# Halving the last tile's mix, and the first weights, with eight warm-up matmuls for eleven

**Profiler page.** One profiled execution on the slowest core, in us unless ns is written; L12 is line 12 of the kernel. 1 busy time (PEld: TensorE's weight loads), 2 busy tenths in 40 slices (PEclk: granted clock), 3 DMA queues, 4 the chain that ended last, 5 costly groups with the idle time before them and its releaser, 6 DMA issues.

```text
span 121.2 us, 1784 instructions; the slowest of 8 cores (120.0 to 121.2 us)
## 1 busy us (share of the span) xinstructions
PE 114.5 (94%) x678; PEld 89.0 (73%) x678; DVE 50.0 (41%) x136; ACT 55.7 (46%) x112; POOL 33.2 (27%) x71
## 2 busy tenths in 40 slices
PE   6999999999999999999999999999999999999730
PEld 6978888888889888888888988888758468374100
DVE  0548930000001950000005995884067095197851
ACT  4232663754100586316111024794129848477670
POOL 1000075758000095004400030000024036063970
PEclk9999888888888888888888888888888888888886
DMA  4899999998600000000000000000000004004035
GB/s 101 192 291 326 311 318 307 279 293 201 264 0 5 0 0 0 0 0 3 5 0 0 5 3 0 0 0 0 0 0 0 5 0 151 24 0 173 0 135 211
DMA packets 5960, 10.92 MB, mean 90 GB/s; under 512 B 576, under 2 KB 704, under 8 KB 5952
## 3 DMA queue, kind: packets, MB, share of 16 engines
q1 hardware_dynamic: 5808, 10.55, 29.0%
q10 hardware_dynamic: 144, 0.26, 0.6%
HBM read 8.72 MB, written 2.10 MB: 89 GB/s over the span
## 4 chain that ended last, share of the span: by engine, by line
PE 91%; POOL 4%; DVE 1%; issue 1%; POOLq 1%
PE ring L316 7%; PE gram L294 7%; PE ring L276 7%; PE ring L278 7%; PE ring L277 7%; PE ring L318 7%; PE ring L317 7%; PE ring L385 4%; PE ring L325 4%; PE ring L258 4%; PE ring L260 3%; PE ring L259 3%; PE gram L277 3%; PE ring L377 3%; PE gram L276 3%; PE ring L378 3%
## 5 line engine op out<-in xcount | busy, mean ns | idle before, releaser
L316 PE MATMUL ring<-lang_hi,hT_hi 128*128 128x512 f32 x32 | 14.2, 444 | 0.0
L317 PE MATMUL ring<-lang_lo,hT_hi 128*128 128x512 f32 x32 | 13.9, 433 | 0.0
L318 PE MATMUL ring<-lang_hi,hT_lo 128*128 128x512 f32 x32 | 13.9, 433 | 0.0
L436 ACT ACTIVATE zT<-ring 128x512 f32<-128x512 f32 x12 | 6.7, 599 | 11.8 <-PE ring L278 9.4
L635 DVE TENSOR_TENSOR lang_lo<-ring,lang_hi 128x512 fp32r<-128x512 f32 x4 | 2.7, 682 | 21.8 <-ACT lang_hi L436 21.8
L780 DVE BATCH_NORM_STATS2 st<-ring 128x6 f32<-128x512 f32 x8 | 5.5, 690 | 13.0 <-PE ring L325 13.0
L660 DVE TENSOR_TENSOR D<-gram,small_in 128x256 f32<-128x256 f32 x4 | 1.6, 419 | 22.0 <-PE gram L294 22.0
L940 POOL TENSOR_TENSOR neg_m<-zero_eps,mv 128x1 f32<-128x1 f32 x11 | 2.6, 237 | 27.4 <-DVE mv L788 27.4
L316 PEld LDWEIGHTS ring<-lang_hi,hT_hi 128*128 128x128 f32 x32 | 7.0, 218 | 4.3 <-issue 2.0
L456 ACT ACTIVATE scale_cols<-scale_turned 32x128 f32<-32x128 f32 x16 | 4.9, 306 | 9.8 <-DVE scale_turned L669 9.5
L294 PEld LDWEIGHTS gram<-zT 128*64 128x64 f32 x256 | 8.7, 155 | 0.8 <-issue 0.8
(11 more groups left out here) (106 smaller groups left out, 261.0 us busy)
## 6 DMA issues: line engine op xcount, KB each, us to landing
stage<-xT SPq DMA_DIRECT2D x8, 256.0 KB, 8.1
stage<-x SPq DMA_DIRECT2D x2, 1024.0 KB, 10.0
out<-stage SPq DMA_DIRECT2D x7, 256.0 KB, 2.1
stage<-w_langT SPq DMA_DIRECT2D x4, 256.0 KB, 6.5
stage<-w_gravT SPq DMA_DIRECT2D x4, 256.0 KB, 7.8
stage<-w_v SPq DMA_DIRECT2D x4, 256.0 KB, 6.6
stage<-w_oT SPq DMA_DIRECT2D x4, 256.0 KB, 7.0
bias_b<-bias SPq DMA_DIRECT2D x1, 256.0 KB, 12.4
```

The lines of the kernel that those rows point to most:

```text
L316: pe.matmul(fill_bank(n), hT_hi[b][:, c, sl], M_hi[:, c, :], start=c == 0, stop=False)
L317: pe.matmul(fill_bank(n), hT_hi[b][:, c, sl], M_lo[:, c, :], start=False, stop=False)
L318: last = pe.matmul(fill_bank(n), hT_lo[b][:, c, sl], M_hi[:, c, :], start=False, stop=c == DC - 1)
L436: act.activation(dst, fill_bank(n), ACT.Copy).then_inc(taken, 1)
```

**Starting point.**

| | before |
|---|---|
| time, median of 3 runs (lowest to highest) | 123.03 us (122.86 to 123.1) |
| the profiled execution: its time, its span | 123.0 us, 121.2 us |
| spans of the 8 cores | 120.0 to 121.2 us |
| TensorE matmul busy | 114.5 us (94%) |
| VectorE, ScalarE, GpSimd busy | 50.0, 55.7, 33.2 us |
| chain that ended last | PE 91%, POOL 4%, DVE 1%, issue 1%, POOLq 1% |
| granted clock, 0 to 10.2 us; 11 to 116.2 us | 1.00; 0.81 |
| waits of TensorE | 1.0 us at the start, 0.5 us before the mix of tile 6 |

**Reference program.**

```python
# x: (128 graphs, 64 nodes, 512), adj: (64, 64), all weights 512 x 512, fp32
z_l, z_g, v = h @ W_lang.T, h @ W_grav.T, h @ W_V.T          # per graph
zn  = z_l / max(norm(z_l), eps)
A_l = max(zn @ zn.T, 0) * not_eye
A_g = exp(-max(|z_g - z_g'|^2, 0) / (2 sigma^2)) * not_eye
K   = w * rows_to_one(A_l * adj) + (1 - w) * rows_to_one(A_g * adj)
x   = layernorm(x + (K @ v) @ W_O.T)
x   = layernorm(x + (adj * adj).T @ x + bias)
```

**Patch.** Eight warm-up matmuls run instead of eleven. Chunk 0 of `w_langT` is loaded by two transfers of 256 columns each, cast by two operations, and `first_z` begins with the products of the first half (high and low tokens) before those of the second. The mix of tile 7 is made in two column halves in two banks, each with its own bias seed on ScalarE, its own sums and its own output on VectorE; the first half is stored by SyncE's queue, the second by ScalarE's.

```diff
-WARM_UP = 11
+WARM_UP = 8
+        last_bank = [mix_bank[LAST][:, 0:HALF], ring[0][:, 0:HALF]]
...
-            sp.dma_start(lang_raw[:, 0, :], w_langT[0:PART, :]).then_inc(lang_loaded[0], 16)
+            for h in range(2):
+                sp.dma_start(lang_raw[:, 0, h * half:(h + 1) * half], w_langT[0:PART, h * half:(h + 1) * half])\
+                    .then_inc(lang_loaded_half[h], 16)
...
-            for t in (0, 1, 2, 3, 4, 5, 7):
+            for t in (0, 1, 2, 3, 4, 5):
                 after_out(sp, t)
                 sp.dma_start(out_tile[t], o[t]).then_inc(out_stored, 16)
+            sp.wait_ge(out_half_ready, 1)
+            sp.dma_start(out_tile[LAST][:, 0:HALF], o[LAST][:, 0:HALF]).then_inc(out_stored, 16)
...
+            def mix_last_half(h):
+                t = LAST
+                pe.wait_ge(bias_half_seeded[h], 1)
+                pe.wait_ge(w1_ready, t + 1)
+                pe.wait_ge(h1_ready, t + 1)
+                by_graph(last_bank[h], W1_scaled[:, t, :], o[t][:, h * HALF:(h + 1) * HALF], t, mix_half_filled[h])
...
-                for j in range(DC):
-                    pe.matmul(fill_bank(j), lang_hi[:, 0, column(j)], hT_hi[0][:, 0, :], start=True, stop=False)
-                pe.wait_ge(split_lo, HT0_LO_FIRST)
-                for j in range(DC):
-                    pe.matmul(fill_bank(j), lang_hi[:, 0, column(j)], hT_lo[0][:, 0, :], start=False, stop=False)
+                for h in range(2):
+                    pe.wait_ge(lang_hi_ready, h + 1)
+                    for j in (2 * h, 2 * h + 1):
+                        pe.matmul(fill_bank(j), lang_hi[:, 0, column(j)], hT_hi[0][:, 0, :], start=True, stop=False)
+                    pe.wait_ge(split_lo, HT0_LO_FIRST)
+                    for j in (2 * h, 2 * h + 1):
+                        pe.matmul(fill_bank(j), lang_hi[:, 0, column(j)], hT_lo[0][:, 0, :], start=False, stop=False)
...
+            def store_last_half():
+                act.wait_ge(out_half_ready, 2)
+                act.dma_start(out_tile[LAST][:, HALF:], o[LAST][:, HALF:]).then_inc(out_stored, 16)
...
-            lang_high(0)
+            lang_high_part(0)
             split(hT_raw0, hT_hi[0], hT_lo[0], 0, HT0_HI[0])
+            lang_high_part(1)
             lang_low(0)
...
-            mix_sums(7)
-            mean_variance(1, 7)
+            mix_sums_half(0)
+            mix_sums_half(1)
+            mean_variance_halves()
             guard_last()
-            out_tile_norm(7)
+            out_half_norm(0)
+            out_half_norm(1)
```

More of the change, by code:

```diff
@@ L16 @@
 QUADRANTS = PART // SQUARE
-WARM_UP = 11
+WARM_UP = 8
 SMALL_COLS = 2 * NODES + 2
+HALF = DIM // 2
+LAST = TILES - 1
 EPS = 1e-8
@@ L25 @@
 Y_FILL = M_FILL + DC
-OUT_ON_DVE = (0, 1, 2, 3, 7)
-OUT_ON_ACT = tuple(t for t in range(TILES) if t not in OUT_ON_DVE)
+OUT_ON_DVE = (0, 1, 2, 3)
+OUT_ON_ACT = tuple(t for t in range(LAST) if t not in OUT_ON_DVE)
 LANG_STEPS = "DIAG SQ SQ_MAX POSITIVE TURNED ROWS COLS DEG DEG_MAX DEG_INV FACTOR SCALED".split()
@@ L101, in build @@
         shift = sb("shift", [PART, TILES])
+        st_last = sb("st_last", [PART, 2, 6])
         ring = [ctx.enter_context(nc.psum_tensor(f"ring{b}", [PART, BLOCK], fp32)) for b in range(4)]
@@ L120, in bank_before @@
             return earlier[-1]
-        lang_loaded = [sem(f"lang_loaded{c}") for c in range(DC)]
+        lang_loaded_half = [sem(f"lang_loaded_half{h}") for h in range(2)]
+        lang_loaded = [None] + [sem(f"lang_loaded{c}") for c in range(1, DC)]
         hT0_loaded = [sem(f"hT0_loaded{c}") for c in range(DC)]
@@ L167, in build @@
         out_ready_dve = sem("out_ready_dve")
+        bias_half_seeded = [sem(f"bias_half_seeded{h}") for h in range(2)]
+        mix_half_filled = [sem(f"mix_half_filled{h}") for h in range(2)]
+        sums_half = sem("sums_half")
+        out_half_ready = sem("out_half_ready")
         LANG_HT0, GRAV_SPLIT = 2 * DC + 1, 3 * DC
@@ L225, in _ @@
             sp.dma_start(hT_raw0[:, 0, :], xT[0, 0]).then_inc(hT0_loaded[0], 16)
-            sp.dma_start(lang_raw[:, 0, :], w_langT[0:PART, :]).then_inc(lang_loaded[0], 16)
+            half = DIM // 2
+            for h in range(2):
+                sp.dma_start(lang_raw[:, 0, h * half:(h + 1) * half], w_langT[0:PART, h * half:(h + 1) * half])\
+                    .then_inc(lang_loaded_half[h], 16)
             load_grav(0)
@@ L247, in _ @@
             sp.dma_start(x_in[1][:, :, :], x_blk[1]).then_inc(x_loaded[1], 16)
-            for t in (0, 1, 2, 3, 4, 5, 7):
+            for t in (0, 1, 2, 3, 4, 5):
                 after_out(sp, t)
                 sp.dma_start(out_tile[t], o[t]).then_inc(out_stored, 16)
-            sp.wait_ge(out_stored, 16 * TILES)
+            sp.wait_ge(out_half_ready, 1)
+            sp.dma_start(out_tile[LAST][:, 0:HALF], o[LAST][:, 0:HALF]).then_inc(out_stored, 16)
+            sp.wait_ge(out_stored, 16 * (TILES + 1))
         @block.tensor
@@ L349, in column @@
                     return slice(j * PART, (j + 1) * PART)
-                pe.wait_ge(lang_hi_ready, 1)
                 pe.wait_ge(split_hi, HT0_HI[0])
-                for j in range(DC):
-                    pe.matmul(fill_bank(j), lang_hi[:, 0, column(j)], hT_hi[0][:, 0, :], start=True, stop=False)
-                pe.wait_ge(split_lo, HT0_LO_FIRST)
-                for j in range(DC):
-                    pe.matmul(fill_bank(j), lang_hi[:, 0, column(j)], hT_lo[0][:, 0, :], start=False, stop=False)
+                for h in range(2):
[5 more added lines that the diff above has]
+                        pe.matmul(fill_bank(j), lang_hi[:, 0, column(j)], hT_lo[0][:, 0, :], start=False, stop=False)
                 pe.wait_ge(split_lo, LANG_LO_FIRST)
@@ L370, in first_z @@
                 for k in range(1, DC):
-                    pe.wait_ge(lang_hi_ready, k + 1)
+                    pe.wait_ge(lang_hi_ready, k + 2)
                     pe.wait_ge(split_hi, HT0_HI[k])
@@ L424, in _ @@
             mix(6)
-            mix(7)
+            mix_last_half(0)
+            mix_last_half(1)
         @block.scalar
@@ L492, in seed_bias, with seed_bias_half @@
                 act.activation(mix_bank[t], bias_b[:, :], ACT.Copy).then_inc(bias_seeded, 1)
+            def seed_bias_half(h):
+                if h == 0:
+                    after_out(act, LAST - 4)
+                else:
+                    act.wait_ge(taken, Y_FILL + TILES - 1)
+                act.activation(last_bank[h], bias_b[:, h * HALF:(h + 1) * HALF], ACT.Copy).then_inc(bias_half_seeded[h], 1)
             def h1(t):
@@ L603, in _ @@
             seed_bias(6)
-            seed_bias(7)
+            seed_bias_half(0)
+            seed_bias_half(1)
             h1(6)
@@ L612, in _ @@
             store_tile(6)
+            store_last_half()
         @block.vector
@@ L619, in lang_high, with lang_high_part @@
                 dve.tensor_copy(lang_hi[:, c, :], lang_raw[:, c, :]).then_inc(lang_hi_ready, 1)
+            def lang_high_part(h):
+                part = slice(h * DIM // 2, (h + 1) * DIM // 2)
+                dve.wait_ge(lang_loaded_half[h], 16)
+                dve.tensor_copy(lang_hi[:, 0, part], lang_raw[:, 0, part]).then_inc(lang_hi_ready, 1)
             def lang_low(c):
-                dve.wait_ge(lang_hi_ready, c + 1)
+                dve.wait_ge(lang_hi_ready, c + 2)
                 dve.tensor_tensor(lang_lo[:, c, :], lang_raw[:, c, :], lang_hi[:, c, :].bitcast(fp32), ALU.subtract)\
@@ L788, in mean_variance, with mix_sums_half, mean_variance_halves, out_half_norm @@
                 dve.bn_aggr(mv[n][:, t, :], st[n][:, t, :]).then_inc(moments[n], 1)
+            def mix_sums_half(h):
+                dve.wait_ge(mix_half_filled[h], 1)
+                dve.bn_stats(st_last[:, h, :], last_bank[h]).then_inc(sums_half, 1)
+            def mean_variance_halves():
+                dve.wait_ge(sums_half, 2)
+                dve.bn_aggr(mv[1][:, LAST, :], st_last[:, :, :]).then_inc(moments[1], 1)
+            def out_half_norm(h):
+                dve.wait_ge(ln_step[1], TILES)
+                dve.tensor_scalar(o[LAST][:, h * HALF:(h + 1) * HALF], last_bank[h], mv[1][:, LAST, 0:1],
+                                  rstd[1][:, LAST:], ALU.subtract, ALU.mult).then_inc(out_half_ready, 1)
             def guard_last():
```

**After the run.** Change in run time: -0.41%.

The kernel after the change takes 122.34 us (median of 13 runs, 121.52 to 123.55) against 122.86 us before (13 runs, 122.62 to 123.1). The ratio is 0.9959 with a 95% interval of 0.9942 to 0.9976, so the change gains about 0.5 us, and the interval lies clear of 1. All ratios leave out the runs in which one die stood apart from the other by clock and span, and those over 1.5% above the fastest run of the same kernel.

The account below looks back on a forecast made before the run. TensorE was taken to bound the kernel, with 91% of the chain of waits. Gains of 0.7 us at the start and 0.3 at the end, about 1.0 with some lost on cores with late weights, gave 122.1 us, range 121.4 to 122.9.

Parts of the forecast that it names:

- the start: Before the first real matmul: sixteen warm-up passes instead of 22 let real work begin sooner, gaining 0.7 us.
- the end: Tile 7 after the last matmul: halved statistics, output and store together gain 0.3 us; the 0.54 us pow stays.
- real work would start 1.38 us earlier: End of warm-up: sixteen passes end near 4.67 us instead of 6.05, with the first weights cast by 4.68.
- only half of this counts: First real matmuls: 1.38 us buys three at about 0.46 us each, which would cost 0.23 each later: 0.7 us.
- the moment of the faster pace: TensorE's first real matmuls: the slow level lasts until about 7 us, a moment taken as fixed.
- The halves of the first weights: Loading of the first weights: matter little; first product a few tenths sooner where weights land late, for one more DMA issue.
- the loads behind the additional transfer have slack: Loads at the start: one more DMA issue goes ahead of them, but their data have slack; no size given.
- statistics that leave 0.3 of 0.70 behind the last matmul: Tile 7 statistics: halved, the second part leaves about 0.3 us of the 0.70 behind the last matmul.
- the output in two pieces: Tile 7 output: the two halves together cost slightly more than 0.81 us, losing 0.1.
- a smaller last store: Last store of tile 7: half as much data, issued on another queue, gains perhaps 0.2 to 0.3 us.
- The way to the other side: Gap between warm-up and first weights delays the fast level 3 us on one core, losing 1.5 us: 123.5 us.
- The chance of 0.10: Whole kernel: chance given to the change being slower, beside 0.79 for faster and 0.11 for within 0.2%.

**Why the prediction was right in the sum, and where it failed.**

The forecast was 122.1 us (121.4 to 122.9) with a gain of about 1.0 us: 0.7 at the start, where TensorE begins real work sooner, and 0.3 at the end, where tile 7 is handled in two halves. Measured were 122.34 us and a gain of 0.5. The direction and the range held, but the range also took in the 122.86 us of the kernel before and would have held without any gain. The start brought somewhat less than forecast, and the end nothing.

**The main cause is the shorter warm-up.** With eleven warm-up matmuls put back into the changed kernel it took 122.73 us beside 122.65 for the kernel before (ratio 1.0004, 0.9985 to 1.0023): no gain is left. With eight matmuls as the only edit, beside the same 122.65, a core at the granted clock of about 0.82 ended at 120.09 us on the mean, against 120.51 in the kernel before: 0.42 us of the about 0.5 that the whole change gains.

**The start: 0.7 us forecast, 0.66 us in the traces, 0.3 to 0.5 us over the runs.** The prediction said that real work would start 1.38 us earlier, and that only half of this counts, because the products before about 7 us run at the slow pace. On six cores at the granted clock of 0.82, the first product started at 4.66 us on the mean, against 5.62 on the eight cores before: 0.96 us, since the weights or tokens were not ready for all of them at 4.67. At the first product with the second weights 0.72 us were left, and at the second chunk of the first weights 0.66. So the size came out nearly right by luck: work started 0.96 us earlier and not 1.38, but two thirds of that was kept and not half. The prediction took the moment of the faster pace as fixed, and it is not: in these two traces it varied from core to core, before 5 us on some and after 7 on others. The second weights held the slowest core for 0.4 us. Over many runs with eight matmuls as the only edit, leaving out the cores that a gap made late (told below), a core ended 0.30 us sooner on one chip (106.49 for 106.79) and 0.42 to 0.49 on another, less than the 0.7.

**The halves of the first weights.** The prediction said that they matter little and that the loads behind the additional transfer have slack. The first held: as the only edit, with the long warm-up, they gave a ratio of 1.0001 (0.9987 to 1.0016). The second did not hold with the short warm-up. In the traces the halves let TensorE begin 0.28 us sooner than the shorter warm-up alone, but the additional issue of 0.47 us sets the second weights back, and TensorE reached these 0.37 us later; over the runs, late cores left out, a core at full clock ended at 106.64 us with both and at 106.49 with the shorter warm-up alone. The slack of the loads was that of the long warm-up, and the change took it away itself.

**The end: 0.3 us forecast, none measured. This is the step that failed.** The prediction's terms were 0.4 us from statistics that leave 0.3 of 0.70 behind the last matmul, a loss of 0.1 from the output in two pieces, and 0.2 to 0.3 from a smaller last store; they add up to 0.5 to 0.6, and it put the sum at 0.3 without saying why. Halving tile 7 as the only edit gave a ratio of 1.0004 (0.9992 to 1.0016). The statistics did end sooner, 0.47 us after the last matmul for 0.74, which is 0.27 and not 0.4. The two outputs of 0.54 us that overlap by 0.08 take 1.00 us for 0.81, so the loss was 0.19 and not 0.1. And the store was not shorter: 128 KB landed 2.1 and 2.2 us after issue, 256 KB 2.1 and 2.2, and from the issue of the last store to the end of the span 2.56 us passed on the mean of the cores with this edit, against 2.44 in the kernel before. That a transfer of half the size lands sooner was taken for granted and read from no row. The size, the issuing queue and the other store in flight changed together, so which of them keeps the small store slow stays open. The Trainium skill, on the page "DMA: Bandwidth & Descriptors", section "Anatomy of one DMA — SWDGE (gpsimd) path", puts a constant of about 2.0 us on a transfer that GpSimd issues, most of it for confirming the last write, and adds the bytes at 436 GB/s; as an estimate by that page, half the size would save 0.3 us. The stores here are issued by SyncE and ScalarE, for which that section gives no figure: the constant agrees with their 2.1 us, and the 0.3 us do not show in them, with another store just ahead.

**The way to the other side did happen, but not where the time was decided.** The prediction said that a gap after the warm-up could postpone the fast pace on a core by 3 us, at a price of 1.5 us. With eight warm-up matmuls as the only edit, half of the runs on cores at full clock had such a late core, with a span of 108.3 to 109.0 us, and took 110.09 to 110.81 us against 108.42 to 108.85 for the others; the price is about 1.7 us, and the kernel before took 109.18. In a trace of the whole change one core waited 1.25 us for its first weights and became fast at about 9.6 us, where a core without the gap did at 6.3: 3.3 us later. With five matmuls all runs were of this kind (110.31 to 110.95 us). The chance of 0.10 was far too low for a chip at full clock, where the median of the runs with that one edit was 109.47 us and so above that of the kernel before. In the measured comparison the time was set by cores held at 0.82, whose mean span was 120.16 us, and a late core at full clock ends at about 108.7, well before them. One of the 13 runs took 123.55 us, with a core at 0.83 that ended at 121.8 us where the others ended at 119.4 to 120.3; that has the size of a late core that is held as well, but no trace of that run shows it.

**What to carry to other kernels.**

Cut a warm-up only as far as the first data surely arrive on the slowest core: of the 1.38 us of slow matmuls saved here only 0.3 to 0.5 us came out at the end, and one idle gap on a core that was still slow cost a run about 1.7 us. Before a last store is halved, look in the trace whether a smaller transfer lands sooner at all, and add up what the second piece costs each engine. On eight cores look at the spans and granted clocks of all cores over many runs, for the median of one chip can hide two or three groups.

**What the runs showed of the hardware, unexpected.**

Cores are held at a granted clock of about 0.82 in pairs: in all runs cores 0 and 1, 2 and 3, 4 and 5, 6 and 7 stand together, at about 0.82 with spans of about 120.5 us or at 0.98 to 1.00 with about 106.8 (three pairs stood between, at 0.89 to 0.92). The Trainium skill, on the page "TensorE: Matmul & The Clock Gate", Part 1, says that a peak-current limiter takes a whole die to 13/16 of the clock once three of its cores run dense matmuls. The value of 0.81 agrees with that; that the whole die goes there together does not, since here one die often has one held pair and one at full clock: so it was in 12 of 22 cases, the two dies in 11 runs of the kernel before on one chip.

How often a pair is held depends on the chip (6 of 140 pairs on one, 24 of 44 and 42 of 68 on others, always with the kernel before) and on the kernel. With the whole change it was 1 of 24 where the kernel before had 24 of 44, and with five warm-up matmuls as the only edit 0 of 24; with eight as the only edit it was 10 of 32 beside 42 of 68 for the kernel before, and with the whole change but eleven warm-up matmuls 33 of 52. On the chip of the measured comparison the whole change had 47 of 60 pairs held, and there the kernel before has a count for one run only, 4 of 4. A pair that is not held ends some 14 us sooner, over twenty-five times the gain measured here, but the time is that of the slowest core, so a single held pair hides it. In the measured comparison a pair was held in each of the 15 runs of the changed kernel whose clocks are known. That the shorter warm-up makes the limit rarer is shown by these counts on two chips; how it does so, whether by the gaps, by cores that start less in step, or otherwise, was not tried and stays open.
